# Attention core: the shift of one head of a pair on GpSimd, values between look and scores, and another order of the first stores and loads

## What was changed

In layers 2 and 3 the shift of the second head of each pair is made by GpSimd and that of the first by VectorE; in layer 0 both are made by GpSimd. In TensorE's order mix and turn stand between the look of a pair and the scores of the pair before, one step later than they stood. The first stores take two images instead of one; the keys are split by token half, both channel halves of the first token half first, and key loads follow them. SyncE stores images 2 and 3, each ahead of the load of the image before, and GpSimd stores none. In layer 0 the loads of later weights are split, half behind the load of image 1 and half behind that of image 2.

```diff
@@ shift of a pair: one head on VectorE (none in the local layer), the rest on GpSimd
+    max_known = sem(tag + "_max_known") if m.local else max_ready
+    shift_by_vector = sem(tag + "_shift_by_vector")
+    vector_heads = () if m.local else (0,)
+    def shift_of(n, s, b):
+        of_head = net.neg_max[:, 2 * s + b, :].rearrange("p (c u) -> p c u", u=1).to_broadcast([P, 2, P])
+        every = net.ident[:, :].rearrange("p (u t) -> p u t", u=1).to_broadcast([P, 2, P])
+        return net.shift[:, s % 2, b, :, :], every, of_head, ALU.mult
...
                 ins.then_inc(max_ready, 1)
-                dve.wait_ge(max_ready, n + 1)
                 if m.local:
-                    chain.step(dve.tensor_tensor(most, most, m.pad_neg[:, s // 2:s // 2 + 1, :].to_broadcast([P, 2, 2]), ALU.min))
-
-                need(dve, scored, 2 * (n - 1))
-                for b in range(2):
-                    of_head = net.neg_max[:, 2 * s + b, :].rearrange("p (c u) -> p c u", u=1).to_broadcast([P, 2, P])
-                    every = net.ident[:, :].rearrange("p (u t) -> p u t", u=1).to_broadcast([P, 2, P])
-                    ins = dve.tensor_tensor(net.shift[:, s % 2, b, :, :], every, of_head, ALU.mult)
-                ins.then_inc(shift_ready, 1)
+                    dve.wait_ge(max_ready, n + 1)
+                    dve.tensor_tensor(most, most, m.pad_neg[:, s // 2:s // 2 + 1, :].to_broadcast([P, 2, 2]),
+                                      ALU.min).then_inc(max_known, 1)
+                for b in vector_heads:
+                    dve.wait_ge(max_known, n + 1)
+                    need(dve, scored, 2 * (n - 1))
+                    dve.tensor_tensor(*shift_of(n, s, b)).then_inc(shift_by_vector, 1)
...
         def _(pool):
+            def shift(i, s):
+                n = i * PAIRS + s
+                pool.wait_ge(max_known, n + 1)
+                need(pool, scored, 2 * (n - 1))
+                for b in range(len(vector_heads), 2):
+                    ins = nc.gpsimd.tensor_tensor(*shift_of(n, s, b))
+                ins.then_inc(shift_ready, 1)
+
             def step(i, s):
+                shift(i, s)
+                if isinstance(i, int):
+                    return
+                if s in (1, 3):
+                    stage_v(i, s // 2)
+                if m.local and s % 2 == 0:
+                    store_heads(i - 1, s // 2)
@@ TensorE: order within a step, and the wait of the scores
             def score(n, s):
-                pe.wait_ge(shift_ready, n + 1)
                 need(pe, exp_done, 2 * (n - 1))
                 for b in range(2):
+                    pe.wait_ge(shift_by_vector if b in vector_heads else shift_ready, n + 1)
...
+    def quad_at(i, s, behind):
+        g = s // 2 - behind
+        return (i, g) if g >= 0 else (i - 1, g + GROUPS)
...
                 look(i, s)
-                if not peeled or n >= 1:
-                    score(n - 1, (s - 1) % PAIRS)
-                if s % 2 == 1 and (not peeled or n >= 3):
-                    mix_at(i, s)
-                if s % 2 == 0 and (not peeled or n >= 4):
-                    turn(i * GROUPS + (s // 2 - 2))
+                if not peeled or s >= 4:
+                    j, g = quad_at(i, s, 2)
+                    if s % 2 == 0:
+                        mix_quad(j, g)
+                    else:
+                        turn(j * GROUPS + g)
+                if not peeled or s >= 1:
+                    score(i * PAIRS + (s - 1), (s - 1) % PAIRS)
@@ ScalarE: take_mix moved in the same way
-                if not early or n >= 1:
-                    exponential(n - 1, (s - 1) % PAIRS, i * GROUPS + (s - 2) // 2)
-                if s % 2 == 1 and (not early or n >= 3):
-                    take_mix(i * GROUPS + (s // 2 - 1))
+                if s % 2 == 0 and (not early or s >= 4):
+                    j, g = quad_at(i, s, 2)
+                    take_mix(j * GROUPS + g)
+                if not early or s >= 1:
+                    exponential(i * PAIRS + (s - 1), (s - 1) % PAIRS, i * GROUPS + (s - 2) // 2)
@@ units of high and low parts: keys by token half, both channel halves of the first token half first
-    units = [(kind, half) for kind in (*range(kinds), KEY) for half in range(2)]
+    units = [(kind, half, 0, IMGS) for kind in range(kinds) for half in range(2)]
+    of_keys = len(units)
+    units += [(KEY, half, 2 * tc, 2 * tc + 2) for tc in range(2) for half in range(2)]
...
-            channels(1, b // 2, b % 2, 4 + b)
+            channels(1, b % 2, b // 2, 4 + b)
@@ SyncE: two images in the first stores, the rest of the stores between the loads
-                    store(sp, *units[n], part, 0, 1, first_written[n])
+                    store(sp, *units[n][0:2], part, 0, 2, first_written[n])
...
+            written(of_keys + 1)
+            for piece in (2, 3):
+                load_keys(sp, 0, piece)
+            sp.wait_ge(high_sb, len(units))
+            sp.wait_ge(low_sb, len(units))
+            for i in (2, 3):
+                for kind in (*range(kinds), KEY):
+                    for half in range(2):
+                        for part in range(2):
+                            store(sp, kind, half, part, i, i + 1, rest_written[i])
+                load_image(i - 1)
+                if prep:
+                    start_loads(net, sp, prep.third[i - 2::2], prep.loaded)
+                sp.wait_ge(rest_written[i], DMA * 2 * (of_keys + 2))
+            load_image(IMGS - 1)
-            if prep:
-                start_loads(net, sp, prep.third, prep.loaded)
...
-            sp.wait_ge(rest_written[0], DMA * 2 * len(units))
-            load_image(1)
-            sp.wait_ge(rest_written[1], DMA * 2 * len(units))
-            with sp.Fori(2, IMGS) as i:
-                load_image(i)
@@ GpSimd: no stores of the rest
-            pool.wait_ge(high_sb, len(units))
-            pool.wait_ge(low_sb, len(units))
-            for n, (first, last) in enumerate(((1, 2), (2, IMGS))):
-                for kind, half in units:
-                    for part in range(2):
-                        store(pool, kind, half, part, first, last, rest_written[n])
```

More of the change, by code:

```diff
@@ L492, in attention @@
     REL = 4
-    units = [(kind, half) for kind in (*range(kinds), KEY) for half in range(2)]
-    first_written = [sem(f"{tag}_first_written{n}") for n in range(len(units))]
-    rest_written = [sem(f"{tag}_rest_written{n}") for n in range(2)]
+    units = [(kind, half, 0, IMGS) for kind in range(kinds) for half in range(2)]
+    of_keys = len(units)
+    units += [(KEY, half, 2 * tc, 2 * tc + 2) for tc in range(2) for half in range(2)]
+    first_written = [sem(f"{tag}_first_written{n}") for n in range(of_keys + 2)]
+    rest_written = {i: sem(f"{tag}_rest_written{i}") for i in (2, 3)}
     query, rel_h, rel_w = (v.rearrange("p h t -> p (h t)").rearrange("p (n a b) -> p n a b", a=SIDE, b=SIDE)
@@ L522, in take_high @@
     def take_high(act, first, last):
-        for kind, half in units[first:last]:
-            act.copy(parts.high[kind][half], parts.values[kind][half]).then_inc(high_sb, 1)
+        for kind, half, i, end in units[first:last]:
+            at = slice(IMG_TOK * i, IMG_TOK * end)
+            act.copy(parts.high[kind][half][:, at], parts.values[kind][half][:, at]).then_inc(high_sb, 1)
     def take_low(dve, first, last):
         for n in range(first, last):
-            kind, half = units[n]
+            kind, half, i, end = units[n]
+            at = slice(IMG_TOK * i, IMG_TOK * end)
             dve.wait_ge(high_sb, n + 1)
-            dve.tensor_tensor(parts.low[kind][half], parts.values[kind][half], parts.high[kind][half], ALU.subtract).then_inc(low_sb, 1)
+            dve.tensor_tensor(parts.low[kind][half][:, at], parts.values[kind][half][:, at], parts.high[kind][half][:, at],
+                              ALU.subtract).then_inc(low_sb, 1)
     def project_tensor(pe):
@@ L598, in project_scalar, with keys @@
             take_high(act, 4, 6)
-        for half in range(2):
-            act.wait_ge(k_sb, 2 * half + 2)
-            take_high(act, 2 * kinds + half, 2 * kinds + half + 1)
-    def project_vector(dve):
[L604 to L609, removed]
+        for b in range(4):
+            if b == 2:
+                act.wait_ge(first_written[of_keys], 2 * DMA)
+                for piece in range(2):
+                    load_keys(act, 0, piece)
+            act.wait_ge(k_sb, b + 1)
+            take_high(act, of_keys + b, of_keys + b + 1)
+    def project_vector(dve):
+        def keys(b):
+            half, tc = b % 2, b // 2
+            dve.wait_ge(qk_ps, 4 + b + 1)
+            dve.tensor_scalar(parts.keys[:, half, 512 * tc:512 * (tc + 1)], ps[0:HC, 4 + b, :],
+                              m.bq[:, 1, half:half + 1], 0.25, ALU.add, ALU.mult).then_inc(k_sb, 1)
         def values(first):
@@ L633, in project_vector @@
                     take_low(dve, 2 + b, 3 + b)
-            take_low(dve, 4, 6)
+            take_low(dve, 4, 5)
```

(96 more changed lines are left out.)

## What the kernel has to compute

```python
attn = jnp.einsum('bqc,bkc->bqk', q * SCALE, k)          # 256 x 256 for each image and head
rel_h = jnp.einsum('bhwc,hkc->bhwk', r_q, Rh)
rel_w = jnp.einsum('bhwc,wkc->bhwk', r_q, Rw)
attn = (attn.reshape(-1, H, W, H, W) + rel_h[:, :, :, :, None] + rel_w[:, :, :, None, :]).reshape(-1, N, N)
attn = jax.nn.softmax(attn, axis=-1)
out = jnp.einsum('bqk,bkc->bqc', attn, v)
```

## Where the time went without the edit

| what | before |
|---|---|
| median of 3 runs | 866.86 us |
| profiled execution, its own time | 863.96 us |
| span of the profile | 862.3 us |
| mean granted TensorE clock | 0.871 |
| TensorE busy | 664.4 us (77%) |
| VectorE busy | 404.2 us (47%) |
| ScalarE busy | 299.2 us (35%) |
| GpSimd busy | 176.3 us (20%) |
| waits of TensorE for keys before a look, layer 0, first image boundary | 13.5 us |
| the same, layer 2 | 7.6 us |
| the same, layer 3 | 7.9 us |

### Its profile

How to read it: one execution, slowest core, us unless ns; L and a number is a source line. 1 busy time by engine, 2 the same in 40 slices (tenths; PEclk the granted TensorE clock), 3 DMA queues, 4 the chain that set the end, 5 groups by cost and what they waited for, 6 DMA issues and landing times. The chain is left out here.

```text
span 862.3 us, 12833 instructions
## 1 busy us (share of the span) xinstructions
PE 664.4 (77%) x3982; PEld 549.1 (64%) x3982; DVE 404.2 (47%) x1045; ACT 299.2 (35%) x594; POOL 176.3 (20%) x202
## 2 busy tenths in 40 slices
PE   4857865797997899939869981099994797699297
PEld 2545644496695899925557771099994366577286
DVE  4546863403445433334658854024441367586501
ACT  2323432213403344414235441044442243245222
POOL 5211110001200144412250002523334207000000
PEclk9978996598997999968889995589998689899699
DMA  3783301432306266423685304448763238750252
GB/s 103 168 227 85 88 19 38 120 87 81 88 1 164 59 173 160 73 48 78 156 260 120 92 7 132 147 90 184 169 139 61 49 97 239 184 132 9 62 127 86
DMA packets 91586, 94.92 MB, mean 110 GB/s; under 512 B 17441, under 2 KB 80180, under 8 KB 91528
## 3 DMA queue, kind: packets, MB, share of 16 engines
q1 hardware_dynamic: 76264, 68.44, 30.6%
q0 software_dynamic: 13600, 24.67, 12.8%
q10 hardware_dynamic: 1680, 1.28, 0.7%
HBM read 66.74 MB, written 27.84 MB: 110 GB/s over the span
## 5 line engine op out<-in xcount | busy, mean ns | idle before, releaser
L825 DVE TENSOR_REDUCE neg_max<-psum 128x4 f32<-128x1024 f32 x72 | 88.0, 1223 | 49.5 <-PE psum L714 48.5
L1920 POOL DMA_INDIRECT sum_scratch<-area,f_row_index x48 | 72.3, 1506 | 185.0 <-DVE area L1871 160.7
L1646 PE MATMUL psum<-w,area 128*112 128x192 f32 (+1 forms) x576 | 96.2, 326 | 0.0
L1646 PEld LDWEIGHTS psum<-w,area 128*112 128x112 f32 (+1 forms) x576 | 93.4, 183 | 0.0
L714 PE MATMUL psum<-k_parts,q_parts 128*128 128x256 f32 x288 | 56.6, 322 | 44.7 <-DMA k_parts<-k_scratch 34.7
L726 PE MATMUL psum<-q_parts,k_parts 128*128 128x256 f32 x288 | 80.2, 308 | 8.0 <-DVE shift L835 7.9
L714 PEld LDWEIGHTS psum<-k_parts,q_parts 128*128 128x128 f32 x288 | 42.1, 205 | 65.2 <-issue 50.8
L727 PE MATMUL psum<-shift,ones_r 128*128 128x256 f32 x288 | 76.3, 295 | 0.0
L1740 DVE TENSOR_TENSOR q_parts<-w,q_parts 128x1536 fp32r<-128x1536 f32 x16 | 28.1, 1758 | 88.8 <-ACT q_parts L1671 88.8
L726 PEld LDWEIGHTS psum<-q_parts,k_parts 128*128 128x128 f32 x288 | 58.4, 203 | 15.6 <-issue 12.1
L788 ACT ACTIVATE area<-psum 128x512 f32<-128x512 f32 x96 | 52.5, 598 | 42.4 <-PE psum L727 42.3
(11 more groups left out here) (234 smaller groups left out, 1270.6 us busy)
## 6 DMA issues: line engine op xcount, KB each, us to landing
w<-in_f_w_dram SPq DMA_DIRECT2D x32, 576.0 KB, 4.7
w<-in_f_w_dram SPq DMA_DIRECT2D x16, 384.0 KB, 5.3
w<-in_f_w_dram SPq DMA_DIRECT2D x32, 192.0 KB, 5.6
q_parts<-q_scratch SPq DMA_DIRECT2D x32, 192.0 KB, 3.3
q_scratch<-area POOLq DMA_DIRECT2D x22, 192.0 KB, 4.3
k_parts<-k_scratch SPq DMA_DIRECT2D x63, 64.0 KB, 2.9
q_parts<-q_scratch SPq DMA_DIRECT2D x32, 96.0 KB, 2.7
q_parts<-q_scratch SPq DMA_DIRECT2D x40, 64.0 KB, 2.5
```

The costliest lines, as they stand in the source:

```text
L825: ins = dve.tensor_reduce(most, ps[:, 0:2, :].rearrange("p b (c k) -> p (b c) k", c=2), AX_X, ALU.max, negate=True)
L1646: ins = pe.matmul(ps[0:R, 6 + c // 2, D * (c % 2):D * (c % 2 + 1)], x.hidden[:, fc, R * c:R * (c + 1)], net.w2[:, b, fc, :], start=(fc == ...
L1920: pool.indirect_dma_start(net.sum_dram[:, :], bass.IndirectOffsetOnAxis(ap=row_index[0:size, b, c:c + 1], axis=0), x.y[0:size, b, c, :], N ...
```

## A guess before measuring

The prediction took VectorE and the load of the next image to set the pace in the attention cores. From 866.9 us it took 22 for shorter steps and 17 net for waits, giving 828 us, between 812 and 848.

## On the chip

The kernel now needs 1.7% less time.

The changed kernel takes 851.75 us (median of 4 runs, 850.96 to 854.55) against 866.66 us for the kernel before on the same chip: a ratio of 0.983, 95% interval 0.980 to 0.986. That is 14.9 us less, where 39 us less was forecast.

A forecast was written before the change was run, and what follows sets the result against it.

The forecast's parts named there:

- the sum: Whole kernel: 866.9 us less 22 for shorter steps and 17 for waits gives 828 us.
- the 17 us that were forecast for them: Waits for the next image's keys: net gain of 17 us after new waits at the second image boundary.
- the shorter steps: Attention cores: two steps about 4.4 us, 0.8 less; over 36 pairs up to 28 us, 22 counted.
- most of it goes: Waits for the next image's keys before looks, 34.7 us in all: most of this was to disappear.
- 4 to 6 us of new waits per layer at the second boundary: Second image boundary: 24 loads and 16 stores cost SyncE some 17 us against 13 us of work.
- no bulk store stood ahead of the load of image 1: SyncE's queue: no bulk store or weight loads ahead of image 1's load, so most of 34.7 us of waits goes.
- That the shift on GpSimd would shorten layers 2 and 3: Layers 2 and 3: one 0.38 us shift leaves VectorE in every step; two steps fall to about 4.4 us.
- GpSimd's time: GpSimd's shift of 256 columns: estimated 0.57 us, perhaps 0.85 us when VectorE is busy beside it.
- the larger stores and the earlier keys: At the start: the larger first stores and the earlier keys cancel.
- the way to the other side: Strongest case against a gain: SyncE's issues and GpSimd's shifts eat both gains, 871 us; slower was given 0.04.
- SyncE's issues as the bound: Part of the 871 us case: SyncE's issues become the bound at every image.
- GpSimd at twice its time: Part of the 871 us case: GpSimd's shifts, at twice the estimate, lie on the path in layer 0.

The follow-up runs named there:

- the runs with the queue changed: Changed kernel with images 2 and 3 in one store (839.55 us), with layer 0's later weights loaded last (841.69 us), or with both edits (832.08 us).
- the best run: Changed kernel with images 2 and 3 stored together and layer 0's later weights loaded behind the last image: 832.08 us, ratio 0.959.

## Looking back

### Why the prediction was wrong

The main cause: the change gained 14.9 us and not 39 because the waits for the next image's keys were moved and not removed. In SyncE's queue the 16 stores of image 3 (9.2 us of issues in layer 2), and in layer 0 the loads of later weights (8.2 us), now stand ahead of the load of image 2. Taking both out of that place, with images 2 and 3 stored together before image 1 is loaded and the weights loaded behind the last image, brought the kernel from 851.75 to 832.08 us, 4 us from the 828 that were forecast. That nearness does not confirm the sum: by this run's profile the waits gave about 16 of the 17 us that were forecast for them, but the shorter steps only some 15 of 22.

The issues of a queue run one behind the other: the first load is issued 0.05 us behind the last store. The Trainium skill, "DMA: Bandwidth & Descriptors", in its section on the anatomy of one DMA (told there of GpSimd's path), says that a wait on a semaphore is made by the issuing sequencer before it hands the transfer on; the trace agrees for SyncE, which in layer 2 stops at 460.80 us for 2.1 us until TensorE's scores have freed the buffer of image 2's next load, and issues nothing else meanwhile.

By the profiles the difference of 12.1 us in the spans splits so. A step treats one pair of heads and has one reduction, so three layers have 69 intervals between reductions. The 36 inside the second to fourth image took 8.4 us less. The 15 of the first image, which has no mix before its fifth step, took 1.0 us less. The 18 at the image boundaries (two at each change of image) took 1.6 us more, where the shorter steps alone would have made them 4.4 us less. So the shorter steps are worth some 13.7 us, and the waits at the boundaries grew by 6.1 us. The other 4.4 us of the gain lie outside the three stretches.

Point by point:

- The step that failed: of 34.7 us of waits for keys "most of it goes", against 4 to 6 us of new waits per layer at the second boundary, net 17 us less; the waits at the boundaries grew by 6.1 us instead. The first boundary of layer 0 did go, from 19.6 to 4.9 us over two steps. But the second cost 9.5, 8.7 and 6.5 us above two ordinary steps in layers 0, 2 and 3, the third of layer 0 another 4.3, and the first of layers 2 and 3 kept 4.4 and 3.9. The prediction had the cause, SyncE at 24 loads and 16 stores, and put it at 17 us against 13 us of work (40 issues at its 2.68 us for six are 17.9), priced as the difference of 4 us at one boundary. It said that no bulk store stood ahead of the load of image 1, where the change puts 16 stores. It left out that layer 0 has the weights ahead of images 2 and 3, and that a wait can cost more than itself: behind that of layer 2 TensorE works at the granted clock 0.50, and the second reduction comes 4.69 us after the first, where the same interval at the next boundary, without a wait, takes 2.09.
- Shorter steps were counted at 22 us and came to some 13.7 us. One term that was too small is the step with the mix: look, mix and scores are 2.74 us of TensorE's work in a row, so that two steps are 4.70 us and not 4.4. The other is the count: the first image, counted like the others, gained almost nothing.
- That the shift on GpSimd would shorten layers 2 and 3 was wrong. Two steps took 5.22 us before and 4.70 after. With both shifts on VectorE, and all else as changed, they take 4.73 and 4.79 us; with the scores ahead of mix and turn again they take 4.84; with both of these undone 4.81 and 4.83. So 0.4 of the 0.5 us came with what was left beside the new stores and loads: each head's scores wait for that head's shift alone and no longer for both, and mix and turn come one step later. The trace points to the first: with both edits undone the scores start 0.58 us behind the look in the step with the mix, before the second shift has ended, where the kernel before started them 0.98 us behind it, after both. In layer 0 it is the other way round: 5.18 us as changed, 5.64 with the shifts on VectorE, 5.83 with the scores first, and 5.64 with both undone, as before (5.62). There the gain needs both edits.
- What the shorter steps gain is partly lost at the next boundary, since the loads set its time: with the scores first, layer 0 had steps that are 13% longer and took 72.0 us instead of 73.2.
- GpSimd's time was well estimated: 0.57 us from its rate, up to 0.85 beside VectorE, for which it gave no row; 0.59 and 0.86 were measured. It did not bound layers 2 and 3.
- At the start the larger stores and the earlier keys were expected to cancel. In layer 2 the first reduction comes 48.05 us behind the first operation of the layer norm instead of 49.40.
- Of the way to the other side, SyncE's issues as the bound came true, at four of the nine boundaries by the runs with the queue changed, and perhaps at the first of layers 2 and 3; GpSimd at twice its time did not, and the steps' gain kept the kernel faster.

What stays open: how much of the 14.9 us comes from the new order of stores and loads by itself, how much from the scores' wait for each head, and how much from mix and turn one step later. With both edits to the shifts and the scores undone the kernel took 854.08 us, hardly more than with them, and no run took these parts from one another. That run's profile gives an estimate: of the 14.1 us that its span is shorter than before, some 8.6 are shorter steps, 1.7 shorter waits at the boundaries, and 3.8 lie outside the three stretches. The first boundary of layers 2 and 3 (7.4 us longest wait in the best run) was not taken apart either; with as many stores of twice the bytes it grew by 3.1 and 2.2 us, and the issues of these stores by 2.5 and 1.9 us.

### What to carry to other kernels

Count what stands ahead of a load in the queue that issues it, in issues and not only in bytes: a store that can wait costs its issue time if the next buffer's load stands behind it in program order. When steps get shorter, check at once whether the next buffer still comes in time, and price a late one with the slow step that may follow. And try the parts of an edit alone, down to the waits that it rewrites: here the one that named it, the shift on another engine, gave two of the three layers almost nothing, and a wait that was split by head stayed in every run.

### What the runs showed of the hardware

A wait can cost TensorE more than its length. Windows of the changed kernel in layer 2 (start to end; time; busy of TensorE, its weight loads, VectorE, ScalarE, GpSimd; granted clock; DMA share and GB/s): ahead of the wait, the wait, behind it, and later.

```profile
443.00:450.00 7.00, 6.85 (x70) 5.59 (x62) 5.57 (x11) 3.55 (x8) 3.15 (x6) 1.00 0.55 152
450.00:457.00 7.00, 1.45 (x13) 1.25 (x11) 2.15 (x5) 1.53 (x3) 0.97 (x2) 0.97 0.74 197
457.00:463.00 6.00, 5.23 (x30) 3.79 (x31) 1.65 (x2) 1.05 (x3) 0.86 (x1) 0.50 0.67 143
463.00:470.00 7.00, 6.70 (x58) 5.62 (x58) 5.17 (x9) 3.95 (x8) 2.21 (x4) 0.97 0.29 87
```

After 6.3 us without a matmul the granted clock is 0.50, the level of 1.2 GHz, for the whole of the next 6 us, though TensorE is busy in them; then it is back at 2.4 GHz. Look, mix and scores take 4.9 us there (from the look at 457.77 to the next at 462.68 us) instead of 2.74. Not every wait costs as much: in the kernel before, after 7.6 us without a matmul at the first boundary of layer 2, the clock was 0.50 for some 3 us of the work behind it, and the second reduction came 2.47 us after the first.

GpSimd's shift takes 0.59 us (half of two in a row) when VectorE does something else and 0.86 us when VectorE begins a shift of its own beside it. Timeline of GpSimd, layer 0 (two shifts) and layer 2 (one):

```profile
61.68 1.18 POOL L921 TENSOR_TENSOR shift<-ident,neg_max 128x256 fp32r<-128x256 f32 x2 [1.65 <-PE psum L752]
...
446.93 0.86 POOL L921 TENSOR_TENSOR shift<-ident,neg_max 128x256 fp32r<-128x256 f32 x1 [1.45 <-DVE neg_max L843]
```

VectorE's own shift, begun 0.03 us earlier, takes 0.43 us, as it does without GpSimd beside it (median 0.42 us with all shifts on VectorE). So only GpSimd's grew, some 0.25 us. The Trainium skill, "SBUF — State Buffer", in its section on who interferes with whom, says that a VectorE instruction with two SBUF inputs contends with a GpSimd instruction that reads SBUF; the trace agrees in so far as GpSimd's shift, which begins second, grows.

SyncE's issues grew with the bytes of the store. In layer 2 six stores of one image took 2.76 to 2.80 us, six stores of two images 2.99 to 3.01 us; the last three of the 16 took 1.39 us with one image each and 2.71 to 3.10 us with two. In layer 3 these last three took 1.37 to 1.40 us and 1.52 to 1.84 us.
